# Macaron block with attention: one-bank maxima, copies issued by ScalarE, normalisation on GpSimd and another order of steps

## The edit

- The saves of q and k and the copies of the maxima's rows are issued by ScalarE instead of SyncE.
- The constant rows of the stacks are filled in four copies each instead of two; those of tiles 4 to 7 are taken from tile 3 and stand in SyncE's order after the load of tile 1.
- ScalarE normalises no chunk any more. In the first stage GpSimd takes over ScalarE's three chunks of five (both normalisations of each); in the last stage it takes over ScalarE's three of five.
- Maxima go through three single banks (88 reductions of one bank) instead of two pairs (44 of two), exponentials through three banks instead of two.
- The last two chunks of the last stage take the banks top0 and top1 instead of misc; the chunks are cut otherwise; tile 7 is now the last tile of the attention, and tile 4 the fourth.
- The weight quantisation loses a step on its chain to the scale factor (the factors enter by other operations), and the scheduler's priorities are other numbers.

```diff
-    ("save", "SP", 0.38, 0.0, None)]
+    ("save", "ACT", 0.42, 0.0, None)]
...
-TOP_UNITS, EXP_BANKS, GROUPS_KEPT, OUTPUTS_KEPT = 2, 2, 4, 2
-BANKS_EACH = 2
+TOP_UNITS, EXP_BANKS, GROUPS_KEPT, OUTPUTS_KEPT = 3, 3, 4, 2
+BANKS_EACH = 1
...
-URGENT = [60.0, 40.0, 20.0, 10.0, 0.0]
-URGENT_WEIGHTS = 45.0
-URGENT_LAST = [0.0, 0.0, 0.0, 0.0, 0.0]
-ENGINES_AT = dict(DVE=3.3, Pool=3.9, PE=3.6, ACT=3.9, SP=13.0)
+URGENT = [71.1, 71.8, 414.6, 26.6, -2.5]
+URGENT_WEIGHTS = 144.9
+URGENT_LAST = [-118.8, -43.2, -35.6, 44.1, -23.9]
+ENGINES_AT = dict(DVE=3.3, Pool=3.9, PE=3.6, ACT=3.9, SP=6.9)
...
-FIRST_ON_ACT, LAST_ON_ACT = (2, 3, 4), (0, 1, 2)
-ATTENTION = [0, 1, 2, 3, 5, 6, 7, 4]
-LAST_CHUNKS = [(0, 2), (2, 2), (5, 1), (6, 2), (4, 1)]
-SOONER = {}
+FIRST_NORMED_BY = ["DVE", "DVE", "Pool", "Pool", "Pool"]
+LAST_NORMED_BY = ["Pool", "Pool", "Pool", "DVE", "DVE"]
+ATTENTION = [0, 1, 2, 4, 3, 6, 5, 7]
+LAST_CHUNKS = [(0, 2), (2, 2), (5, 2), (7, 1), (4, 1)]
+LAST_BANKS = ["misc", "misc", "misc", "top0", "top1"]
+SOONER = {"o_recip": 53.7, "save": -23.2, "load": 41.8, "split": 42.0, "maxT": 50.3, "exp": 8.4,
+           "o_copy": 21.3, "fill": 28.3, "b_v_copy": 48.0, "back": -24.2, "scores": -7.7, "pv": -29.7, "max_rows": 55.2}
+
+FILLS = [(1, 1), (2, 2), (4, 2), (6, 2)]
+FILLED_FROM = [0, 0, 3, 3]
...
+        for g, (i0, n) in enumerate(FILLS):
+            self.step("fill", g, "SP", 1.8, [("load", (1, PARTS))] if FILLED_FROM[g] else [], least=6.9)
...
-            last = [self.step("max_rows", i, "SP", 0.76, last)]
+            last = [self.step("max_rows", i, "ACT", 0.76, last)]
...
-            for tiles, filled in ((slice(1, 2), early_filled), (slice(2, TILES), late_filled)):
-                k = tiles.stop - tiles.start
-                for stack in (q_stack, k_stack):
-                    sp.dma_start(stack[ROWS:P, tiles].rearrange("r i h t -> r i (h t)"),
-                                 stack[ROWS:P, 0].rearrange("r h t -> r (h t)").unsqueeze(1)
-                                 .to_broadcast([P - ROWS, k, H * P])).then_inc(filled, 16)
...
-                    sp.dma_start(q_stack[ROWS:ROWS + PARTS, n], max_T[:, n, :]).then_inc(max_rows[n], 16)
+                elif step == "fill":
...
+                elif kind == "normed":
...
+                    pool.wait_ge(*after(step[:2] + "rstd", n))
+                    for i in range(tiles.start, tiles.stop):
+                        last = G.tensor_scalar(dst[:, i, :], src[:, i, :], mv[:, i, 0:1], r[:, i:i + 1], ALU.subtract, ALU.mult)
+                    last.then_inc(done(step, n), 1)
...
+                elif step == "save":
+                    tiles, _ = chunk(step, n)
+                    act.wait_ge(*after("b_p3", n))
+                    nc.scalar.dma_start(scratch[tiles].rearrange("i s n r t -> r (i s n) t"),
+                                        qk_parts[:, tiles].rearrange("r i s n t -> r (i s n) t")).then_inc(saved[n], 16)
+                elif step == "max_rows":
...
+                    nc.scalar.dma_start(q_stack[ROWS:ROWS + PARTS, n], max_T[:, n, :]).then_inc(max_rows[n], 16)
...
+                    if shared == "misc":
+                        pe.wait_ge(*read[shared])
+                    else:
+                        pe.wait_ge(*after("top", products[-1]))
```

More of the change, by code:

```diff
@@ L56 @@
 HOP, OWN_HOP = 0.13, 0.06
-DMA_LAG = dict(save=2.6, load=2.8, max_rows=2.3, store=2.0)
+DMA_LAG = dict(save=2.6, load=2.8, max_rows=2.3, store=2.0, fill=5.0)
 PE_LAG = 0.17
 OVERLAP = dict(DVE=0.06, ACT=0.08, Pool=0.03, PE=0.0, SP=0.0)
-TOP_UNITS, EXP_BANKS, GROUPS_KEPT, OUTPUTS_KEPT = 2, 2, 4, 2
-BANKS_EACH = 2
+TOP_UNITS, EXP_BANKS, GROUPS_KEPT, OUTPUTS_KEPT = 3, 3, 4, 2
+BANKS_EACH = 1
 FACTOR_STEPS, WEIGHT_STEPS, SPLIT_STEPS = EXP_TERMS + 2, 13, 4
@@ L119, in chain, with normalised @@
         return after
-    def normalised(self, steps, on_dve):
-        if not on_dve:
-            return steps
-        return [(s, "DVE", 0.1, 0.23, None) if s.endswith("normed") else (s, *rest) for s, *rest in steps
+    def normalised(self, steps, engine):
+        if engine == "ACT":
+            return steps
+        fixed, each = dict(DVE=(0.1, 0.23), Pool=(0.1, 0.45))[engine]
+        return [(s, engine, fixed, each, None) if s.endswith("normed") else (s, *rest) for s, *rest in steps
                 if not s.endswith("nmr")]
@@ L146, in describe @@
         weights = last
-        self.also("weight", 4, ("act_factor", FACTOR_STEPS - 1))
+        self.also("weight", 6, ("act_factor", FACTOR_STEPS - 1))
         self.step("wT", 0, "PE", 0.85, [], "top0", TAKE, least=WT_AT)
@@ L159, in describe @@
         for c, (i0, n) in enumerate(self.first):
-            steps = self.normalised(FIRST, c not in FIRST_ON_ACT)
+            steps = self.normalised(FIRST, FIRST_NORMED_BY[c])
             self.chain(steps, c, n, FIRST_BANKS[c], [], X_AT[c])
@@ L172, in describe @@
             self.chain(VALUES, c, n, FIRST_BANKS[c], [("b_p3", c), ones])
+        for g, (i0, n) in enumerate(FILLS):
+            self.step("fill", g, "SP", 1.8, [("load", (1, PARTS))] if FILLED_FROM[g] else [], least=6.9)
+        fill_of = {i: g for g, (i0, n) in enumerate(FILLS) for i in range(i0, i0 + n)}
         tops, exps, groups = [], [], []
@@ L178, in describe @@
             for u in range(self.top_units(i)):
-                ready = [("load", (i, PARTS)), *weights, ("wT_copy", 0)] + tops[-TOP_UNITS:][:1] * (len(tops) >= TOP_UNITS)
+                ready = [("fill", fill_of[i])] if i else []
+                ready += [("load", (i, PARTS)), *weights, ("wT_copy", 0)] + tops[-TOP_UNITS:][:1] * (len(tops) >= TOP_UNITS)
                 made = self.step("products", (i, u), "PE", BANKS_EACH * (cols + heads * P) * 0.00043, ready)
@@ L211, in describe @@
         for c, (i0, n) in enumerate(self.last):
-            steps = self.normalised(LAST, c not in LAST_ON_ACT)
-            self.chain(steps, c, n, "misc", [("o_norm", i) for i in range(i0, i0 + n)])
+            steps = self.normalised(LAST, LAST_NORMED_BY[c])
+            ready = [("o_norm", i) for i in range(i0, i0 + n)]
+            if LAST_BANKS[c] != "misc":
+                ready += tops[-TOP_UNITS:]
+            self.chain(steps, c, n, LAST_BANKS[c], ready)
             for name, *_ in steps:
@@ L235, in lag @@
             engine = nodes[node]["engine"]
-            if engine == "SP":
+            if node[0] in DMA_LAG:
                 return DMA_LAG[node[0]]
@@ L337, in macaron_block @@
         inv_factor = sb("inv_factor", [P, NB + 1])
-        w_amax, w_floor, w_pow2, w_unit, w_inv, w_scale = [sb(f"w_{n}", [P, NB]) for n in ("amax", "floor", "pow2", "unit", "inv", "scale")]
+        w_amax, w_floor, w_pow2, w_inv, w_half, w_scale = [sb(f"w_{n}", [P, NB]) for n in ("amax", "floor", "pow2", "inv", "half", "scale")]
         w_tmp = [sb(f"w_tmp{n}", [P, D]) for n in range(4)]
@@ L396, in macaron_block @@
             for n in ("consts_set", "deltas_loaded", "ffn_w_loaded", "weights_loaded", "bias_loaded")]
-        tanh_done, fills_set, early_filled, late_filled = [
-            ctx.enter_context(nc.semaphore(n)) for n in ("tanh_done", "fills_set", "early_filled", "late_filled")]
+        tanh_done, fills_set = [ctx.enter_context(nc.semaphore(n)) for n in ("tanh_done", "fills_set")]
+        filled = [ctx.enter_context(nc.semaphore(f"filled{g}")) for g in range(len(FILLS))]
         x_loaded, saved = [[ctx.enter_context(nc.semaphore(f"{name}{c}")) for c in range(len(plan.first))]
@@ L445, in _ @@
                 sp.dma_start(x_in[:, i0:i0 + n, :], x_tiles[:, i0:i0 + n, :]).then_inc(x_loaded[c], 16)
-            sp.wait_ge(fills_set, 2)
-            for tiles, filled in ((slice(1, 2), early_filled), (slice(2, TILES), late_filled)):
-                k = tiles.stop - tiles.start
-                for stack in (q_stack, k_stack):
-                    sp.dma_start(stack[ROWS:P, tiles].rearrange("r i h t -> r i (h t)"),
-                                 stack[ROWS:P, 0].rearrange("r h t -> r (h t)").unsqueeze(1)
-                                 .to_broadcast([P - ROWS, k, H * P])).then_inc(filled, 16)
-            for step, n in plan.steps_of("SP"):
[L456 to L461, removed]
+            for step, n in plan.steps_of("SP"):
+                if step == "load":
                     i, part = n
@@ L472, in _ @@
                                      scratch[i, 1].rearrange("n (d h) t -> d n (h t)", d=DH)).then_inc(loaded[i], 16)
[L473 to L477, removed]
-                    sp.dma_start(q_stack[ROWS:ROWS + PARTS, n], max_T[:, n, :]).then_inc(max_rows[n], 16)
+                elif step == "fill":
+                    tiles = slice(FILLS[n][0], sum(FILLS[n]))
+                    source = FILLED_FROM[n]
+                    if source:
+                        sp.wait_ge(filled[1], 2 * 16)
+                    else:
+                        sp.wait_ge(fills_set, 2)
+                    for stack in (q_stack, k_stack):
```

(44 more changed lines are left out.)

## What the kernel has to compute

```python
# x: (16, 512, 128); 16 heads of 8; all weights 128 x 128
def ffn(x, weight, bias, delta_w, delta_act):
    x_q = mxfp4_pseudo_quant(x, delta_act)                  # blocks of 32: amax -> power of two -> round to FP4
    w_q = mxfp4_pseudo_quant(weight, delta_w.reshape(-1, 1))
    return einsum('bsd,od->bso', x_q, w_q) + bias

def attn(x, Wq, Wk, Wv, Wo):
    q, k, v = heads(x @ Wq.T), heads(x @ Wk.T), heads(x @ Wv.T)
    logits = where(causal_mask, neg, einsum('bhqd,bhkd->bhqk', q, k) * 8 ** -0.5)
    e = exp(logits - max(logits))
    return merge(einsum('bhqk,bhkd->bhqd', e / sum(e), v)) @ Wo.T

x = x + 0.5 * ffn(layernorm(x))
x = x + attn(layernorm(x))
x = x + 0.5 * ffn(layernorm(x))
```

## Baseline

| | |
|---|---|
| median of the runs | 154.23 us |
| the profiled execution's own time | 154.44 us |
| span of its slowest core (core 3) | 152.9 us |
| PE / DVE / ACT / POOL busy | 107.9 / 99.6 / 78.7 / 45.8 us |
| first products for maxima (PE, top) | begin at 36.81 us |
| first reduction of maxima (DVE) | begins at 37.96 us |
| the 44 reductions of maxima | 47.6 us in all |
| the 88 exponentials | 45.2 us in all, 23.1 us idle ahead of them |
| last tile's output copied (ACT, o_T) | begins 134.92 us, 0.60 us long |
| its transposes back (PE, L975) | begin 137.90 us |

### Its profile

The page is one execution under the profiler, slowest core; times in us unless marked ns, Lnnn a source line. Parts: engine busy times, 40 slices in busy tenths (PEclk is TensorE's granted clock), DMA queues, the critical chain, the costliest instruction groups (busy, mean ns, idle before and its releaser), DMA issues.

```text
span 152.9 us, 4396 instructions; the slowest of 8 cores (149.2 to 152.9 us)
## 1 busy us (share of the span) xinstructions
PE 107.9 (71%) x1379; PEld 75.7 (50%) x1379; DVE 99.6 (65%) x269; ACT 78.7 (51%) x173; POOL 45.8 (30%) x119
## 2 busy tenths in 40 slices
PE   0021378488855937999999999999798787955232
PEld 0010246255544625665877777777576565733021
DVE  4799996800991852489985967896835770226870
ACT  3773327444315525538555767676778968620010
POOL 7662222400207201511313132353434212602200
PEclk9999999758999997799999999999999999995555
DMA  2588888645464663226400000000000000110001
GB/s 39 144 195 173 171 173 169 129 134 174 107 193 117 174 155 94 76 43 185 119 2 10 3 0 8 4 0 4 5 8 2 4 2 4 34 39 0 17 0 51
DMA packets 12278, 11.33 MB, mean 74 GB/s; under 512 B 7504, under 2 KB 10320, under 8 KB 12256
## 3 DMA queue, kind: packets, MB, share of 16 engines
q1 hardware_dynamic: 11968, 11.05, 29.3%
q10 hardware_dynamic: 288, 0.00, 0.1%
HBM read 5.64 MB, written 2.10 MB: 51 GB/s over the span
## 4 chain that ended last, share of the span: by engine, by line
PE 51%; issue 12%; DVE 9%; DMA 8%; ACT 7%; SPq 7%; POOL 2%; POOLq 1%; ACTq 0%; DVEq 0%
PE exp L835 16%; PE pv L835 12%; PE top L835 12%; PE misc L835 6%; SPq L471 4%; DMA q_stack<-max_T 3%; ACT probs L634 3%; PE misc L975 3%; DMA qk_scratch<-qk_parts 3%; DMA delta<-L_ffn_delta_w 2%; SPq L466 2%; ACT qk_parts L565 1%; PE misc L983 1%; POOL b_rstd L528 1%; ACT zT L565 1%
## 5 line engine op out<-in xcount | busy, mean ns | idle before, releaser
L812 DVE TENSOR_REDUCE neg_max<-top 128x2 f32<-128x768 f32 (+3 forms) x44 | 47.6, 1122 | 21.4 <-PE top L835 21.2
L634 ACT ACTIVATE probs<-exp 128x512 f32<-128x512 f32 (+1 forms) x88 | 45.2, 557 | 23.1 <-PE exp L835 22.6
L835 PE MATMUL exp<-q_stack,k_stack 128*128 128x128 bf16 x320 | 29.3, 223 | 9.5 <-DMA q_stack<-max_T 6.3
L543 POOL TENSOR_SCALAR_AFFINE_SELECT probs<-probs 128x512 f32<-128x512 f32 x32 | 20.1, 636 | 48.7 <-ACT probs L634 48.6
L835 PEld LDWEIGHTS exp<-q_stack,k_stack 128*128 128x128 bf16 x320 | 19.7, 98 | 19.0 <-issue 16.8
L835 PE MATMUL top<-k_stack,q_stack 128*128 128x512 bf16 (+3 forms) x128 | 27.4, 302 | 1.0 <-DMA k_stack<-qk_scratch 0.7
L835 PE MATMUL pv<-probs,values 128*32 128x128 f32 x640 | 23.1, 278 | 1.1 <-POOL probs L543 0.7
L835 PE MATMUL top<-causal,ident_bf 128*128 128x128 bf16 (+2 forms) x88 | 21.6, 246 | 0.0
L835 PEld LDWEIGHTS pv<-probs,values 128*32 128x32 f32 x640 | 16.2, 111 | 4.8 <-issue 3.1
L835 PEld LDWEIGHTS top<-k_stack,q_stack 128*128 128x128 bf16 x128 | 11.4, 98 | 8.2 <-issue 3.2
L835 PEld LDWEIGHTS top<-causal,ident_bf 128*128 128x128 bf16 x88 | 8.7, 98 | 0.4
(11 more groups left out here) (125 smaller groups left out, 159.6 us busy)
## 6 DMA issues: line engine op xcount, KB each, us to landing
q_stack<-qk_scratch SPq DMA_DIRECT2D x8, 288.0 KB
k_stack<-qk_scratch SPq DMA_DIRECT2D x24, 96.0 KB
q_stack<-q_stack SPq DMA_DIRECT2D x1, 1344.0 KB
k_stack<-k_stack SPq DMA_DIRECT2D x1, 1344.0 KB
qk_scratch<-qk_parts SPq DMA_DIRECT2D x3, 384.0 KB, 3.9
x_in<-L_attn_x SPq DMA_DIRECT2D x3, 128.0 KB, 2.9
qk_scratch<-qk_parts SPq DMA_DIRECT2D x2, 192.0 KB, 4.6
out<-x_in SPq DMA_DIRECT2D x3, 128.0 KB, 1.8
```

The source lines that it names most:

```text
L543: G.affine_select(out=own, in_=own, compare_op=ALU.is_ge, fill=0.0, base=0, pattern=[[0, HG], [1, P]], channel_multiplier=-1).then_inc(don ...
L634: nc.scalar.activation(probs[:, group % GROUPS_KEPT, start:start + width], EXP[scores.index(n) % len(EXP)][:, 0:width], ACT.Exp, scale=SCALE)\
L812: V.tensor_reduce(neg_max[:, i, heads[0]:heads[0] + BANKS_EACH * len(heads)], by_bank[:, :, 0:len(heads) * width].rearrange("p b (h k) -> ...
L835: return nc.tensor.matmul(out, lhsT, rhs, start=start, stop=True, skip_group_check=True)
```

## Measured

The edit cost 3.8% of the run time.

The changed kernel takes 159.77 us (median of four runs, 158.98 to 161.11), the kernel before 154.3 us beside it. The ratio is 1.038, with a 95% interval of 1.029 to 1.047: slower by 3.8%. The profiled execution's slowest core is core 5, with a span of 157.8 us.

The account below looks back on a forecast made before the run. TensorE was taken to bound the middle of the attention (28.9 of 33.0 us busy), with waits outside it. Terms: 154.2 - 3.4 - 2 - 2.5 - 3.4 + 1 + 2 = 145.9; forecast 146.0 us, range 141.5 to 151.0.

Parts of the forecast that it names:

- lighter early traffic: Start of the kernel: half of the fills move behind the first loads, so the first tile's maxima may start about 2 us sooner.
- On ScalarE's queue the rows of maxima go out at once, 3.4 us back: Second tile's rows of maxima, copied late behind SyncE's loads: issued right after their own copy on ScalarE, 3.4 us back.
- Three banks for exponentials: Middle of the attention, 100 to 133 us: TensorE writes ahead of ScalarE, giving back 2.5 of 4.1 us idle.
- The longer reductions: VectorE's maxima: halving 44 reductions adds 44 x 0.15 = 6.6 us, mostly off the path; 1 us charged.
- ScalarE's issues: Eight copies of maxima and five saves issued by ScalarE, about 9 us; 2 us charged for delayed exponentials.
- The tail: Last 19.9 us: own banks for the last two chunks give back 2.4 us, an uninterleaved last chunk about 1 us.
- The path to a slower time: ScalarE's 9 us of issues and VectorE's 6.6 us both on the path, banks giving nothing: about 161 us.

## Afterwards

### Why the prediction was wrong

**The main cause of the slower time is the late fills.** The change issues 1.8 MB of constant rows, for tiles 4 to 7, among the loads at 46.5 to 52.8 us instead of near 9 us. There they meet the save of tiles 4 and 5 and the first tile's rows of maxima, on which TensorE waits: those 12 KB take 10.96 us to land on the slowest core, and the save takes 12.63 us on another. With the fills put back to the start and nothing else touched, the kernel takes 152.5 us instead of 159.8, the rows land in 3.9 to 5.7 us on its eight cores instead of 6.4 to 11.0, and the first exponential starts at 52.0 to 57.4 us instead of 56.8 to 63.2. With half of those bytes late it takes 155.7 us. With late fills alone put into the kernel before, that one goes from 154.7 to 164.5 us. There the rows of maxima are still issued by SyncE, and what grows is their wait in its queue: the second tile's are issued at 63.16 us instead of 55.17 (core 5) and land in 2.37.

**The step that failed: lighter early traffic was counted as a gain of 2 us, and no price was set on where the bytes went.** The early traffic did get lighter: from 14 to 34 us the DMA share fell from 0.71 to 0.19. But little there was waiting for it. The load behind the save of tile 0 follows 2.4 to 2.5 us after the save's issue on every core, with the fills late and with the fills early alike. With the normalisations on VectorE, where that save is issued some 2 us sooner and meets more of the early traffic, late fills do shorten it (2.4 us against 2.4 to 5.7), but the first products begin at 35.7 to 38.9 us against 36.1 to 38.7, which is next to nothing. And the first products for maxima, forecast some 2 us sooner, begin at 39.2 to 42.3 us by core where they began at 36.3 to 39.3 before. The page before shows where the bytes could hurt: the loads and saves already keep the DMA engines at three to six tenths from 38 to 61 us, and the chain of waits there goes from a save through SyncE's issues of loads to a copy of maxima. From 46 to 62 us the queues moved 154 GB/s before and 198 now (core 5). At 150 to 200 GB/s, 1.8 MB are 9 to 12 us, an estimate of what a term for them could have been; putting them back gave 7.3 us.

**"On ScalarE's queue the rows of maxima go out at once, 3.4 us back" failed too.** They do go out at once: with early fills, the first is issued at 46.85 us, right behind its copy. But it then takes 5.40 us, and the second 4.81; the second tile's rows, which waited behind the loads in SyncE's queue before, took 3.52 us on that core. The 3.4 us were all of TensorE's idle time from 50 to 58.3 us, while the wait to issue was only 1.8 us of it on the slowest core: the rows were ready at 50.93 us and issued at 52.74.

```profile
50.66 0.27 ACT L565 ACTIVATE max_T<-misc 48x128 bf16<-48x128 bf16 x1
```

A second queue took away the wait to issue and not the wait to land. Loads of SyncE's queue and the save of tiles 4 and 5, 384 KB issued 1.6 us ahead on ScalarE's own queue, are under way beside the first rows; which of them lengthens the copy wasn't separated. The Trainium skill, page "DMA: Bandwidth & Descriptors", section "Issuing engines are not separate DMA queues", says that copies of the scalar, sync and gpsimd engines run on the same 16 DMA engines and interleave. By that rule the traces agree: a 12 KB copy on ScalarE's queue took 10.96, 7.20 and 5.40 us with 1.8, 0.9 and 0 MB of late fills on SyncE's (core 5).

**GpSimd's normalisations had no term.** A tile takes 830 ns there, 485 on ScalarE before, 335 on VectorE, and they stand in GpSimd's order ahead of the next chunks' variances. From 20 to 30 us GpSimd is busy 8.06 us (3.29 before), and the save of tile 1 goes out at 36.05 us. With them on VectorE it goes out at 31.55, and the first products for maxima begin at 35.7 to 38.9 us by core instead of 39.2 to 42.3. With them on VectorE and early fills the kernel takes 149.7 us instead of 152.5. The Trainium skill, page "GPSIMD Engine Reference", in its opening, calls GpSimd the wrong choice for ordinary elementwise arithmetic, VectorE being roughly 2x faster; the trace has 830 against 335 ns, 2.5 times.

**Three banks for exponentials: TensorE's waits went away, more than forecast; what the banks alone give stays open.** 2.5 of 4.1 us of TensorE's idle time were to come back. From 90 to 130 us TensorE is busy 39.98 of 40 us, and from the first exponential to the last it is 73.7 to 79.4 us by core instead of 81.4 to 85.1. With the banks put back, the fills early and the order made anew, the kernel takes 162.9 us against 152.5, though an unknown part of this is the order.

**The longer reductions: right.** 6.6 us on VectorE were forecast at 0.15 us each; the trace has 0.14 us for the one of 1024 columns. Summed instruction by instruction, 88 x 634 ns = 55.8 us stand against 44 x 1122 ns = 49.4, so 6.4 us more; the busy time grew by 3.8 us only (47.6 to 51.4), as instructions that follow one another overlap. With late fills undone the kernel is no slower than before (152.5 us), so they aren't the cause.

**ScalarE's issues: the size right, the price not tested.** About 9 us were forecast, 2 us of them charged. On core 5 the five saves and eight rows take 10.4 us to issue, 3.38 of them the first rows' alone. No run puts them back to SyncE by themselves.

**The tail: 3.4 us forecast, 1.1 at most measured** (18.0 us behind the start of the last output copy before, 16.9 after). Counted from the start of the last exponential nothing came back: 20.2 us before and after. The last tile's transposes back still take the shared bank; they begin 1.2 us after the copy's end (141.53 to 142.70) instead of 2.4. And the last chunk wasn't alone: three chunks of two tiles, whose steps share VectorE with it, write their output at 148.28, 150.59 and 153.88 us, and the last one at 155.58.

The path to a slower time that the prediction named, ScalarE's issues and VectorE's fixed costs, at about 161 us, came near the number by another cause: with those issues and the short reductions kept and only the fills put back, the kernel takes 152.5 us.

### What to carry to other kernels

When a bulk copy is moved "out of the way", look at the DMA share of the stretch it goes to and at which small copies stand in the chain there; price its bytes at that stretch's rate. Issuing the small copy from another engine didn't save it here from the bytes that were already under way. A new buffer layout or order should be measured without the movement of transfers that came with it: here a gain (149.7 us against 154.7) and a loss (159.8 against 154.3) differ only in where the fills stand and which engine normalises three chunks.

### What was not expected of the hardware

The issue of a copy itself became long while other copies were piled up ahead of it. On SyncE's queue the four equal fills took 0.84, 0.81, 1.76 and 2.71 us to issue on core 5, and ScalarE's issue of 12 KB took 3.38 us there and 1.4 to 2.2 us on the other seven cores; with early fills it took 1.2 to 1.6 us, and 0.74 us later, when less was under way. On core 5 that issue ends at 54.68 us, and ScalarE's next instruction starts at 54.79. And the cost of late bytes was close to even: 3.2 us for the first 0.9 MB, 4.1 us for the second, from runs that spread over 2 us each.
